# New orders in the drain of the interference stage and in the top layers, and a last tile split straight from PSUM

**Profiler page.** One profiled execution on the slowest core, in us unless ns is written; L12 is line 12 of the kernel. 1 busy time (PEld: TensorE's weight loads), 2 busy tenths in 40 slices (PEclk: granted clock), 3 DMA queues, 4 the chain that ended last, 5 costly groups with the idle time before them and its releaser, 6 DMA issues. The chain is left out here.

```text
span 2929.0 us, 31319 instructions
## 1 busy us (share of the span) xinstructions
PE 2660.9 (91%) x11488; PEld 2168.7 (74%) x11488; DVE 2113.6 (72%) x1933; ACT 985.8 (34%) x1244; POOL 1283.9 (44%) x569
## 2 busy tenths in 40 slices
PE   7999999999897989989799999769998699996687
PEld 5888788877676777878588888658886487775565
DVE  6556765898788978586559999897557268888643
ACT  3222322344344544333312222323322333334244
POOL 3012422451646022200047777666655557888500
PEclk9999999999999999999899999879999799998889
DMA  6454745689677996655533333536664633334010
GB/s 251 159 201 137 271 160 169 227 273 359 252 245 279 313 372 236 257 202 199 201 87 88 92 88 101 151 87 180 180 175 119 206 96 97 94 105 147 30 57 1
DMA packets 420556, 508.35 MB, mean 174 GB/s; under 512 B 29986, under 2 KB 301234, under 8 KB 410548
## 3 DMA queue, kind: packets, MB, share of 16 engines
q1 hardware_dynamic: 294052, 378.32, 38.9%
q10 hardware_dynamic: 125296, 127.96, 13.1%
q0 software_dynamic: 1056, 0.08, 0.1%
HBM read 381.46 MB, written 124.78 MB: 173 GB/s over the span
## 5 line engine op out<-in xcount | busy, mean ns | idle before, releaser
L1209 POOL TENSOR_TENSOR qkv_prod<-q,k 128x2048 f32<-128x2048 f32 x64 | 295.8, 4624 | 327.6 <-ACT k L871 236.8
L701 PE MATMUL acc<-moving_hi,enc_w_hi 128*128 128x512 f32 x960 | 383.1, 399 | 51.4 <-DVE enc_w_lo L522 41.0
L964 PE MATMUL qkv_ps<-moving_hi,s_in 128*128 128x512 f32 x1280 | 401.2, 395 | 22.2 <-DMA s_in<-encoded 22.2
L701 PE MATMUL acc<-spare_hi,enc_w_hi 128*128 128x512 f32 x944 | 375.3, 398 | 36.7 <-DVE enc_w_lo L522 35.3
L701 PE MATMUL acc<-moving_lo,enc_w_hi 128*128 128x512 f32 x960 | 379.3, 395 | 0.0
L701 PE MATMUL acc<-moving_hi,enc_w_lo 128*128 128x512 f32 x960 | 378.6, 394 | 0.0
L701 PE MATMUL acc<-spare_lo,enc_w_hi 128*128 128x512 f32 x944 | 372.5, 395 | 0.0
L701 PE MATMUL acc<-spare_hi,enc_w_lo 128*128 128x512 f32 x944 | 372.2, 394 | 0.0
L627 POOL TENSOR_TENSOR op_a<-op_a,op_b 128x1024 f32<-128x1024 f32 x60 | 184.3, 3094 | 367.4 <-DMA op_b<-enc_h 275.2
L512 DVE TENSOR_TENSOR enc_w_a<-enc_w_a,enc_w_kept 128x1024 f32<-128x1024 f32 x170 | 254.4, 1497 | 117.3 <-DMA enc_w_a<-in_w_stream 117.0
L361 ACT ACTIVATE enc_w_hi<-enc_w_a 128x1024 fp32r<-128x1024 f32 x170 | 180.2, 1060 | 405.2 <-DVE enc_w_a L512 293.8
(11 more groups left out here) (287 smaller groups left out, 5123.3 us busy)
## 6 DMA issues: line engine op xcount, KB each, us to landing
enc_w_a<-in_w_stream SPq DMA_DIRECT2D x170, 512.0 KB, 4.2
s_in<-encoded SPq DMA_DIRECT2D x512, 128.0 KB, 2.4
enc_w_kept<-in_w_stream SPq DMA_DIRECT2D x68, 512.0 KB, 5.2
ln_ring<-enc_z SPq DMA_DIRECT2D x128, 256.0 KB, 6.2
attended<-attn_staged ACTq DMA_DIRECT2D x128, 256.0 KB, 2.9
a_in<-attended SPq DMA_DIRECT2D x256, 128.0 KB, 2.2
op_a<-enc_h SPq DMA_DIRECT2D x28, 1024.0 KB, 11.4
op_b<-enc_h SPq DMA_DIRECT2D x20, 1024.0 KB, 13.3
```

The lines of the kernel that those rows point to most:

```text
L701: last = nc.tensor.matmul(bank(step, j), a[:, k, j * P:(j + 1) * P], b[:, k, :], start=q == 0 and k == 0 and i == 0, stop=q == 1 and k == ...
L964: last = nc.tensor.matmul(ps[:, g % BANKS, :], s_in[:, x % RING, c, a, :], weights[w][:, c, :], start=start and i == 0, stop=stop and i == ...
L1209: nc.gpsimd.tensor_tensor(prod[:, e, :, :], q_slot(t, n)[:, e:e + 1, :].broadcast_to([P, N, D]), k[:, t % 2, e, :, :], ALU.mult).then_inc( ...
```

**Starting point.**

| what | us |
|---|---|
| median of 3 runs | 2933.58 |
| the profiled execution | 2930.75 |
| its span | 2929.0 |
| PE, DVE, ACT, POOL busy | 2660.9, 2113.6, 985.8, 1283.9 |

**Reference program.**

```python
norm = jnp.sqrt(jnp.sum(sup_r ** 2 + sup_i ** 2, axis=-1, keepdims=True) + 1e-08)
sup_r = sup_r / norm
sup_i = sup_i / norm
mr = sup_r @ meas_Mr.T - sup_i @ meas_Mi.T
mi = sup_r @ meas_Mi.T + sup_i @ meas_Mr.T
amp = jnp.sqrt(mr ** 2 + mi ** 2)
out = jax.nn.gelu(_layernorm(amp @ post_W.T + post_b) * post_g + post_be)
...
h = jnp.concatenate([z, r_x], axis=1)
h = jnp.maximum(h @ W_top1 + b_top1, 0.0)
h = jnp.maximum(h @ W_top2 + b_top2, 0.0)
y = h @ W_top3
```

**Patch.** Three things are done. The lists of TensorE, VectorE and ScalarE behind the last interference matmul stand in a new order. Of the second half, only tiles 4 to 6 are stored and loaded back; tile 7's high part is copied from the transposes' PSUM bank (`last_high`) and its low part subtracted from the same bank (`last_low`), and its store is gone. The first half's `top_1` stands behind the second half's `measure`, and its `top_2` ahead of the second half's `top_1`. Besides, `measure` begins once one of its two weight matrices is split, and `top_2`'s weights are loaded after the last transposes.

```diff
...
             def load_x(h, e):
-                sp.dma_start(x_raw[h][:, e * CK:(e + 1) * CK, :],
-                             dram["sup"][e * CK:(e + 1) * CK, :, h * BH:(h + 1) * BH].rearrange("c p b -> p c b")
+                count = BH - h * P
+                sp.dma_start(x_raw[h][:, e * CK:(e + 1) * CK, 0:count],
+                             dram["sup"][e * CK:(e + 1) * CK, :, h * BH:h * BH + count].rearrange("c p b -> p c b")
...
             def load_tail_w(m):
...
             def all_sent(h):
                 for u in range(2):
-                    sp.wait_ge(sent[u], 16 * (TILES // 4) * (h + 1))
+                    sp.wait_ge(sent[u], 16 * ((TILES // 4) * (h + 1) - h * u))
...
             load_x(1, 0), load_x(1, 1)
+            sp.wait_ge(turned, 2 * TILES)
...
+            def last_high(e):
+                act.wait_ge(turned, 2 * TILES - 1 + e)
+                nc.scalar.activation(x_hi[1][:, e * CK:(e + 1) * CK, BH - P:BH], ps_t[:, :, :], ACT.Copy).then_inc(turn_copied, 1)
+
             def send(t):
...
             def x_high(h, e):
                 act.wait_ge(x_landed[e], 16 * (h + 1))
-                part = slice(e * CK, (e + 1) * CK)
-                nc.scalar.activation(x_hi[h][:, part, :], x_raw[h][:, part, :], ACT.Copy).then_inc(s["x_hi"], 1)
+                part, count = slice(e * CK, (e + 1) * CK), BH - h * P
+                nc.scalar.activation(x_hi[h][:, part, 0:count], x_raw[h][:, part, 0:count], ACT.Copy).then_inc(s["x_hi"], 1)
             def w_high(m):
...
             evict(TILES - 1, 3), square_real(14), square_imag(14)
-            negate_mi(0)
-            root(14), copy_turned(5, 0)
+            copy_turned(5, 0), negate_mi(0)
+            root(14), copy_turned(5, 1), send(5)
+            square_real(15), square_imag(15), root(15)
             negate_mi(1), squares(0)
-            square_real(15), square_imag(15), copy_turned(5, 1), send(5)
+            norm_root(6), normalize(6)
             amplitude(0), squares(1)
-            root(15), norm_root(6)
+            copy_turned(6, 0), copy_turned(6, 1), send(6)
+            w_high(2), amplitude(1), squares(2), amplitude(2), squares(3), amplitude(3)
             act.wait_ge(s["cols_landed"], 32)
-            w_high(2), squares(2), amplitude(1)
-            normalize(6)
-            squares(3), amplitude(2)
-            copy_turned(6, 0), copy_turned(6, 1), send(6)
-            amplitude(3)
-            norm_root(7), normalize(7), copy_turned(7, 0), copy_turned(7, 1), send(7)
+            norm_root(7), normalize(7)
+            x_high(1, 0), last_high(0), x_high(1, 1), last_high(1)
             for c in range(CK):
                 bias(c)
-            x_high(1, 0), x_high(1, 1)
+            w_high(3), squares(4)
             for c in range(CK):
                 p_squares(c)
-            w_high(3)
-            deviation(0)
-            squares(4), amplitude(4)
+            amplitude(4), squares(5)
+            deviation(0), amplitude(5)
...
             for c in range(CK):
                 z_high(c)
-            for i in range(CK + 1, 2 * CK):
-                squares(i), amplitude(i)
...
             nc.scalar.activation(w2_hi[:, :, :], w2_raw[:, :, :], ACT.Copy).then_inc(s["w2_hi"], 1)
+            for i in range(CK + 2, 2 * CK):
+                squares(i), amplitude(i)
+            relu(0), t_high(0)
             for c in range(CK):
                 bias(CK + c)
+            relu(1), t_high(1)
             for c in range(CK):
                 p_squares(CK + c)
-            relu(0), t_high(0), relu(1), t_high(1)
             deviation(1)
+            relu(2), t_high(2), relu(3), t_high(3)
             for c in range(CK):
-                gelu(CK + c)
-            for c in range(CK):
-                z_high(CK + c)
-            relu(2), t_high(2), relu(3), t_high(3)
+                gelu(CK + c), z_high(CK + c)
+            relu_2(0), relu_2(1)
             relu(CK), relu(CK + 1), t_high(CK), relu(CK + 2), t_high(CK + 1), relu(CK + 3), t_high(CK + 2), t_high(CK + 3)
-            for i in range(4):
-                relu_2(i)
-            copy_y(0), copy_y(1)
+            copy_y(0)
+            relu_2(2), relu_2(3), copy_y(1)
             for u in range(2):
-                act.wait_ge(sent[u], 16 * (TILES // 2))
+                act.wait_ge(sent[u], 16 * (TILES // 2 - u))
...
         def _(pe):
...
                     pe.wait_ge(turn_copied, 2 * t + e)
+                if t == TILES - 1 and e:
+                    pe.wait_ge(s["last_lo"], 1)
...
                 pe.wait_ge(s["x_lo"], 2 * h + 2)
-                pe.wait_ge(s["w_lo"], 2)
+                pe.wait_ge(s["w_lo"], 1)
...
                     pe.wait_ge(power, 3 * TILES)
-                    pe.wait_ge(turn_copied, 2 * TILES)
+                    pe.wait_ge(s["last_lo"], 2)
                 products(r_bank, *mr, *xr, last=False)
-                products(i_bank, *mi, *xr, last=False)
-                products(i_bank, *mr, *xi, first=False)
+                products(i_bank, *mr, *xi, last=False)
+                pe.wait_ge(s["w_lo"], 2)
+                products(i_bank, *mi, *xr, first=False)
...
-            measure(0)
-            turn(TILES - 3, 1)
-            measure(1), measure(2), measure(3)
-            for t in range(TILES - 2, TILES):
-                turn(t, 0), turn(t, 1)
-            for c in range(CK):
-                post(c)
+            turn(5, 1)
+            measure(0), measure(1)
+            turn(6, 0), turn(6, 1)
+            measure(2), measure(3)
+            post(0)
+            turn(7, 0), turn(7, 1)
+            post(1), post(2), post(3)
+            measure(CK)
             statistic(0, 0, "p_sum", "stat1")
-            measure(CK)
+            measure(CK + 1)
             statistic(0, 1, "p_sum2", "stat2")
-            measure(CK + 1), measure(CK + 2), measure(CK + 3)
+            measure(CK + 2), measure(CK + 3)
+            top_1(0)
             for c in range(CK):
                 post(CK + c)
+            top_1(1)
             statistic(1, 0, "p_sum", "stat1")
-            top_1(0), top_1(1)
+            top_1(2), top_1(3)
             statistic(1, 1, "p_sum2", "stat2")
-            top_1(2), top_1(3)
+            top_2(0), top_2(1)
             for c in range(CK):
                 top_1(CK + c)
-            for i in range(4):
-                top_2(i)
-            top_3(0), top_3(1)
+            top_3(0)
+            top_2(2), top_2(3), top_3(1)
...
         def _(dve):
...
             def x_low(h, e):
                 dve.wait_ge(s["x_hi"], 2 * h + e + 1)
+                part, count = slice(e * CK, (e + 1) * CK), BH - h * P
+                minus(x_lo[h][:, part, 0:count], x_raw[h][:, part, 0:count], x_hi[h][:, part, 0:count], "x_lo")
+
+            def last_low(e):
+                dve.wait_ge(turn_copied, 2 * TILES - 1 + e)
                 part = slice(e * CK, (e + 1) * CK)
-                minus(x_lo[h][:, part, :], x_raw[h][:, part, :], x_hi[h][:, part, :], "x_lo")
+                minus(x_lo[1][:, part, BH - P:BH], ps_t[:, :, :], x_hi[1][:, part, BH - P:BH], "last_lo")
             def w_low(m):
...
-            x_low(0, 1), w_low(0)
-            sum_squares(14), invert(14), make_units(14)
-            w_low(1), add_powers(0)
-            sum_power(6)
-            sum_squares(15), invert(15), make_units(15)
-            amp_low(0), add_powers(1)
-            mix(14), weigh(14), invert_norm(6)
-            amp_low(1), add_powers(2)
+            sum_squares(14), x_low(0, 1), invert(14), make_units(14)
+            w_low(0), sum_squares(15), w_low(1), invert(15), make_units(15)
+            sum_power(6), add_powers(0), invert_norm(6)
+            mix(14), weigh(14)
+            amp_low(0), add_powers(1), w_low(2)
             mix(15), weigh(15)
-            amp_low(2), add_powers(3), w_low(2), amp_low(3)
-            sum_power(7), invert_norm(7)
-
-            sum_columns(0)
-            x_low(1, 0), x_low(1, 1)
-            centre(0), sum_squares_of(0)
-            w_low(3)
-            invert_deviation(0), scale_rows(0)
-            add_powers(4), amp_low(4)
+            amp_low(1), add_powers(2), amp_low(2)
+            sum_power(7), add_powers(3), invert_norm(7), amp_low(3)
+            x_low(1, 0), last_low(0), x_low(1, 1), last_low(1)
+
+            sum_columns(0), w_low(3)
+            add_powers(4), centre(0), sum_squares_of(0), amp_low(4)
+            add_powers(5), invert_deviation(0), amp_low(5), scale_rows(0)
             for c in range(CK):
                 z_low(c)
-            for i in range(CK + 1, 2 * CK):
-                add_powers(i), amp_low(i)
...
             minus(w2_lo[:, :, :], w2_raw[:, :, :], w2_hi[:, :, :], "w2_lo")
+            for i in range(CK + 2, 2 * CK):
+                add_powers(i), amp_low(i)
+            add_x(0), t_low(0)
             sum_columns(1)
-            centre(1), sum_squares_of(1)
-            add_x(0), add_x(1)
+            add_x(1), centre(1), t_low(1)
+            sum_squares_of(1)
```

(5 more changed lines are left out.)

**Estimate beforehand.** A chain over VectorE, ScalarE and GpSimd to the last tile, then TensorE's products, then a last statistics chain were taken as the bound. 27 + 2 - 1 = 28 us, from 2933.6 to 2906 us, range 2896 to 2917.

**Effect.** New time over old: 0.9881, so faster.

The changed kernel took 2901.27 us (median of 4 runs, 2896.61 to 2904.58) against 2935.44 us before (2932.79 to 2938.3), a ratio of 0.9881 with a 95% interval of 0.9868 to 0.9895: 34 us, or 1.2%, faster. The profiled execution took 2901.56 us, its span is 2899.8 us.

The account below looks back on a forecast made before the run.

Parts of the forecast that it names:

- the last unit's reciprocal: VectorE in the drain: unit 15's reciprocal moves from 2747.15 to an estimated 2721, 26 us earlier.
- from that reciprocal to the last transposes: End of the drain: 42.4 us as before, plus some 6 us for a weight split and an amplitude; transposes at 2770.
- The mis-sized term: Transposes to second half's first product: four posts (10.9 us) and 5 us of waiting; product at 2786, 27 us early.
- the second half's products run at full clock: TensorE, second half's products: full clock returns an estimated 2 us.
- the last statistics' chain: Post results to second-half z, 21.93 us before: 4 us longer, from one more top product, two relus, copies, low parts.
- the part behind z: After z: two top_2 products (5.4 us) gone, last low part exposed (2.5 us); cancels the 4 us within 1 us.
- The way to the other side: TensorE waits in fixed order for tile 6's or 7's transposes, products at half clock: 2942 us; chance slower 0.02.

**Why the prediction was right, and where its terms were off.**

The kernel became 34 us faster, from 2935.44 to 2901.27 us, and **the main cause is that the last interference unit (15) no longer stands behind the first measured chunks in the in-order lists of ScalarE and VectorE**. Rows of before, VectorE's and then ScalarE's:

```profile
2734.85 0.69 DVE L1878 TENSOR_TENSOR tail_real<-tail_real,tail_imag 128x512 f32<-128x512 f32 x1 [15.20 <-ACT tail_imag L1496]
...
2737.11 1.21 DVE L1800 TENSOR_TENSOR mag<-mag,inv_ps 128x1024 f32<-128x1024 f32 x1
2747.15 6.56 DVE L1804 RECIPROCAL inv_ps<-mag 128x1024 f32<-128x1024 f32 x1 [8.82 <-ACT mag L1451]
```

```profile
2745.08 0.60 ACT L1495 ACTIVATE tail_real<-ri_ps 128x512 f32<-128x512 f32 x1 [6.15 <-PE ri_ps L1697]
2745.58 0.59 ACT L1496 ACTIVATE tail_imag<-ri_ps 128x512 f32<-128x512 f32 x1
2746.05 1.06 ACT L1451 ACTIVATE mag<-mag 128x1024 f32<-128x1024 f32 x1
```

VectorE waited 15.20 us for the first measured chunk's squares, and the sum for unit 15 (2737.11) stood behind that; ScalarE's own squares of unit 15 stood behind the same chunk. The root (2746.05) then stood behind the second chunk's squares. Those two chunks take 96 matmuls. With unit 15 put back there in the changed kernel the time rose to 2919.33 us, by 18.1 us, and by 20.5 us in the traces from a common mark (the start of the last instruction of unit 13, the last unit ahead of the drain). The second cause is the missing round trip of the last tile through DRAM: with the store and reload put back alone the time was 2910.86 us, 9.6 us more, and 10.6 from the mark. The order of the top layers and the place of VectorE's splits (of x and of one weight, ahead of unit 14 before) are small: 3.3 us and 3.9 us from the mark when undone alone, neither visible in the timed medians. In each of these four differences 1 to 1.5 us, the share of the clock, are no part of the edit: in the profile of the changed kernel alone TensorE's clock rose during the first post product (4.32 us, against 5.28 or 5.29). The four add up to 38.2 us, 33.6 without that share, where the whole is 34.6, so together they account for about all of the gain.

The prediction was 2906 us, 28 us less than before. Point by point, with distances from that mark:

- It said that the drain holds the end by the last unit's reciprocal, which would come 26 us earlier. It came 30.4 us earlier (51.70 to 21.32 us behind the mark). The size was about right but the reason given was not: the prediction named VectorE's splits of x and of two weights ahead of unit 14, and no wait for the measured chunks. Only one of the two weight splits stood there; the other (2717.36 us) stood between the two units. Putting that weight's split and the one of x back cost 3.9 us from the mark, 2.8 without the share of the clock. The waits of 15.20 and 8.82 us in the rows above weren't named. With unit 15 alone moved ahead of the measured chunks in the old kernel, and the splits left where they were, the reciprocal came 25.3 us earlier and the kernel took 2921.89 us, 12 us less than before.
- It said that from that reciprocal to the last transposes the distance would be 42.4 us again, with 6 more for a weight split and an amplitude. It was 54.3 us (2722.16 to 2776.43). One post product now stands ahead of the transposes (4.32 us), the scaling of unit 15 waited 4.70 us for GpSimd, which wasn't done with unit 14, and the amplitudes and the split are in it. So the distance was 6 us longer than forecast, and the reciprocal 4 us earlier than forecast. These two misses nearly cancel, by luck: the transposes were predicted at 2770 and came at 2771.0, after taking off the 5.4 us by which this execution was late at the mark.
- **The mis-sized term** is the distance from the last transposes to the second half's first product, 16 us by the prediction: four posts (10.9) and 5 of waiting. It was 10.76 us. The first of the four posts runs ahead of the transposes, so only three (8.2 us) are behind them, and the wait for the low part was 1.50 us. So this product came 31.0 us earlier in place of 27.
- It said that the second half's products run at full clock and give back 2 us. From the first product to the last squares it took 47.10 us before and 45.52 after, so 1.6. The clock alone gave 2.6 (the first 48 matmuls took 13.52 us before and 10.88 after); 0.86 of it went to the first statistic, which now stands in this stretch.
- It left out the wait ahead of the second half's posts. One `top_1` product moved into the place where TensorE waited for the last amplitude, and the stretch from the last squares to the last post result fell from 17.52 to 15.18 us: 2.3 us more gain. The posts began no sooner (3.91 us behind the squares before, 3.92 after). TensorE was idle for 1.24 us in place of 3.95, and the first 24 matmuls of the posts took 5.61 us at full clock in place of 7.97 us, of which the larger part ran at half clock.
- It said that the last statistics' chain grows by 4 us and the part behind z shrinks by 2.9. Measured: 21.93 to 25.02 us (3.1 more) and 29.61 to 26.89 (2.7 less). They cancel, as was said.

The sum by what was measured is 31.0 + 1.6 + 2.3 - 3.1 + 2.7 = 34.5 us; by the prediction 27 + 2 - 1 = 28. The result lies 5 us below the forecast and inside the range of 2896 to 2917 us: of the terms of the sum only two missed by more than 1 us, the first product (4.0) and the wait that was left out (2.3), and within the first the two misses in the drain had cancelled. Of the 31.0 us, 1 to 1.5 are the earlier rise of the clock in this one profile.

The way to the other side was that TensorE, in its fixed new order, waits for transposes and loses its clock. It did wait at these places, but for 1.3 us (tile 6) and 1.5 us (tile 7), and the matmuls behind both waits came 0.23 us apart. Between tile 6's transposes and the second half's products only the 4.78 us ahead of the first post cost clock, with matmuls 0.43 us apart until about 2775 us (granted clock 0.50).

**What to carry to other kernels.**

When work of the next stage is woven into an engine's in-order list, every entry behind it inherits its waits. Look for entries of the critical chain that stand behind entries waiting for another engine, and ask what the whole list ahead of an instruction waits for, not only what its own semaphore names. Moving one such entry pays only as far as the next one of its kind: here unit 15's entries moved in the old kernel gave 11 us from the mark, and the same entries held back in the changed kernel cost 20. Data that has just been made in PSUM can be split from there, and only the part that was stored long ago be loaded back.

**What the runs showed of the hardware that was not expected.**

GpSimd and VectorE slow each other down when both work on two operands in SBUF. GpSimd's first two pair products of a unit, in the timeline after, once beside VectorE's splits and sum and once beside the short reductions behind unit 15:

```profile
2716.28 7.66 POOL L2003 TENSOR_TENSOR pair_dots<-unit 128x768 f32<-128x768 f32 x2 [5.34 <-DVE unit L1818]
...
2735.78 4.46 POOL L2003 TENSOR_TENSOR pair_dots<-unit 128x768 f32<-128x768 f32 x2 [1.99 <-DVE unit L1818]
```

The same two instructions took 7.66 and 4.46 us. Beside the second pair it was VectorE that was held: its reduction over two SBUF operands at 2736.40 us took 2.16 us, where the one before it took 0.69. The other side pays too: VectorE's split of a weight took 4.42 us before, beside two folds of GpSimd (2701.89 us), and 2.28 us in the changed kernel (2716.12 us), where it was GpSimd's pair product that took longer (with the splits put back ahead of unit 14 it took 3.58 us). The Trainium skill (GPSIMD Engine Reference, Key points) says that GpSimd shares its SBUF interfaces with VectorE and contends with instructions that have two SBUF inputs. The trace agrees. So the weight split that was moved out of the way of unit 14's reciprocal ran beside that unit's pair products, and the scaling of unit 15 waited 4.70 us for GpSimd; with the splits ahead of unit 14 this wait was 2.75 us.

The Trainium skill (Perfetto Trace Analysis, Tensor Engine Instruction) says that ScalarE, VectorE and GpSimd run their queued instructions strictly in order. The trace agrees: unit 15's root, whose sum VectorE had finished at 2738.3 us before, started at 2746.05 us, behind squares that waited 6.15 us for TensorE.
